# Table split moved to VectorE and GpSimd, and no attention work for a unit past the last

### What is the reference?

```python
# first block: attention over the 1024 pixels, 8 heads of 32, with a position bias
xn   = (x - mean) / sqrt(var + EPS) * gamma
q, k, v = split(einsum('oc,bcn->bon', w_qkv, xn))
bias = cpb_bias(32, w0, b0, w1, b1, w2, b2)   # a 3-layer network of relative positions
attn = softmax(q @ k * scale + bias)           # exact row maximum taken off first
x    = w_out @ (attn @ v) + x
# second block, on the tokens
t = t + attention_with_rotary_term(layernorm(t), W, b)
t = t + sinkhorn_top_k_experts(layernorm(t), gate_weight, experts)
```

### What does the change do?

In the setup, ScalarE writes only the fp32 table, and VectorE copies it piece by piece to fp16. The mirrored table is split by GpSimd alone, at the start of the token phase, into another part of the bias buffer; the eight stores of the halves are issued at chunk 1 and no longer ahead of all chunks. Both attentions leave out the row maxima, loads of queries, keys and values, and moves of maxima that belong to a unit past the last; the final waits count accordingly.

```diff
                             if kind == 0 and u == 1:
+                                tables.mirror(sp)
...
-                        if kind == 0:
-                            tables.high(act)
...
                         if kind == 1:
                             early.fill(pool)
+                        else:
+                            tables.split(pool)
...
-                        else:
-                            tables.low(dve)
...
-                    early_jobs.append([(u, *EARLY[i])] if EARLY[i] and n < NU * KTU else [])
-                    late_jobs.append([])
-                    if n < NU * KTU:
-                        late_jobs[n] += ([(u - 1, MH)] if i == 0 else []) + [(u, *LATE[i])]
+                    early_jobs.append([(u, *EARLY[i])] if EARLY[i] and u < NU else [])
+                    late_jobs.append([(u - 1, MH)] if i == 0 and u <= NU else [])
+                    if u < NU:
+                        late_jobs[n].append((u, *LATE[i]))
...
-                                if u % NC == 0:
+                                if u % NC == 0 and q + 1 < NG:
...
-                                move_maxima(sp, u + 1, job_at[(u + 1, MH)] + 1)
+                                if u + 1 < NU:
+                                    move_maxima(sp, u + 1, job_at[(u + 1, MH)] + 1)
...
-                    step_jobs.append(([(u - 1, MH)] if i == 0 else []) + [(u, 2 * i), (u, 2 * i + 1)])
+                    step_jobs.append(([(u - 1, MH)] if i == 0 and u <= NU else []) +
+                                     ([(u, 2 * i), (u, 2 * i + 1)] if u < NU else []))
...
-                m_high = zf[0:H, 0:SIDE * SIDE].bitcast(F16)[:, 0:SIDE * SIDE]
+                m_high = zf[0:H, H * ZU * W // 2:H * ZU * W // 2 + SIDE * SIDE].bitcast(F16)[:, 0:SIDE * SIDE]
...
-                    sp.wait_ge(net_act, NETL)
+                    sp.wait_ge(tab_half, NR)
                     sp.dma_start(tdram, tab_h).then_inc(tab_out, 16)
...
-                            if layer == 2:
-                                nc.scalar.activation(tab_h[:, c * RC:(c + 1) * RC], PS[0:rows, n % 4, 0:RC], ACT.Identity, bias=b_)
...
+                    for c in range(NR):
+                        dve.wait_ge(net_act, 2 * NR + c + 1)
+                        nc.vector.tensor_copy(tab_h[:, c * RC:(c + 1) * RC], tab[:, c * RC:(c + 1) * RC]).then_inc(tab_half, 1)
...
-            def high(act):
-                nc.scalar.copy(m_high, mirrored).then_inc(mir_high, 1)
-
-            def low(dve):
-                dve.wait_ge(mir_high, 1)
-                nc.vector.tensor_tensor(m_low, mirrored, m_high, ALU.subtract).then_inc(mir_low, 1)
+            def split(pool):
+                nc.gpsimd.tensor_copy(m_high, mirrored).then_inc(mir_high, 1)
+                pool.wait_ge(mir_high, 1)
+                nc.gpsimd.tensor_tensor(m_low, mirrored, m_high, ALU.subtract).then_inc(mir_low, 1)
...
+            def mirror(sp):
                 sp.wait_ge(mir_low, 1)
                 for s, half in enumerate((m_high, m_low)):
...
             def window(sp, r):
                 if r == 0:
                     sp.wait_ge(win_out, 16 * BP)
-                    sp.wait_ge(mir_out, 128)
...
             def turn(sp, n):
...
+                if n == 0:
+                    sp.wait_ge(mir_out, 128)
```

More of the change, by code:

```diff
@@ L103, in build @@
         NCH = B * NC
-        Tables = namedtuple("Tables", "high low spread window turn")
+        Tables = namedtuple("Tables", "split spread mirror window turn")
         Early = namedtuple("Early", "rooms scratch sems jobs after load_tables load_tokens fill product reduce move loaded")
@@ L261, in _ @@
                                 sp.dma_start(x1_dram[b, :, :, tok], xin[:, (u + 2) % XR]).then_inc(x_stored[(u + 2) % XR], 16)
+                            if kind == 0 and u == 1:
+                                tables.mirror(sp)
                             if kind == 0 and 0 <= u < ROWS:
@@ L719, in _ @@
                             for n in range(2):
-                                sp.wait_ge(stk[n], LOADS * (NG // 2))
-                                sp.wait_ge(v_in[n], 16 * (NG // 2))
-                                sp.wait_ge(m_in[n], 16 * HG * (NU // 2))
+                                sp.wait_ge(stk[n], LOADS * (NG // 2 - 1 + n))
+                                sp.wait_ge(v_in[n], 16 * (NG // 2 - 1 + n))
+                                sp.wait_ge(m_in[n], 16 * HG * (NU // 2 - 1 + n))
                         @block.tensor
@@ L1061, in _ @@
                                     load_group(sp, q + 1, (b0 + (q + 1) // G) % B, (q + 1) % G)
-                                if u % UB == 0:
+                                if u % UB == 0 and bb + 1 < NB:
                                     if bb >= 1:
@@ L1080, in _ @@
                                 sp.wait_ge(out_st[n], 16 * (NB // 2))
-                                sp.wait_ge(stk[n], LOADS * (NG // 2))
-                                sp.wait_ge(v_in[n], 16 * (NB // 2))
-                                sp.wait_ge(m_in[n], 16 * HG * (NU // 2))
+                                sp.wait_ge(stk[n], LOADS * (NG // 2 - 1 + n))
+                                sp.wait_ge(v_in[n], 16 * (NB // 2 - 1 + n))
+                                sp.wait_ge(m_in[n], 16 * HG * (NU // 2 - 1 + n))
                         @block.tensor
@@ L1236, in setup @@
                 mirrored = bass.AP(queries, SIDE * SIDE - 1, [[queries.shape[1], H], [-1, SIDE * SIDE]])
-                m_high = zf[0:H, 0:SIDE * SIDE].bitcast(F16)[:, 0:SIDE * SIDE]
-                m_low = zf[0:H, 0:SIDE * SIDE].bitcast(F16)[:, SIDE * SIDE:2 * SIDE * SIDE]
+                m_high = zf[0:H, H * ZU * W // 2:H * ZU * W // 2 + SIDE * SIDE].bitcast(F16)[:, 0:SIDE * SIDE]
+                m_low = zf[0:H, H * ZU * W // 2:H * ZU * W // 2 + SIDE * SIDE].bitcast(F16)[:, SIDE * SIDE:2 * SIDE * SIDE]
                 tab_h = keys[0:H, 2 * N:4 * N].bitcast(F16)[:, 0:SIDE * SIDE]
@@ L1254, in setup @@
                 net_in, w_in, g_in, cst_in, e_in = (ssem(n) for n in ("net_in", "w_in", "g_in", "cst_in", "e_in"))
-                net_mm, net_act, net_dve = ssem("net_mm"), ssem("net_act"), ssem("net_dve")
+                net_mm, net_act, net_dve, tab_half = ssem("net_mm"), ssem("net_act"), ssem("net_dve"), ssem("tab_half")
                 centring, g_scaled, w_mid, w_high, w_low = (ssem(n) for n in ("centring", "g_scaled", "w_mid", "w_high", "w_low"))
@@ L1269, in setup @@
                 block = blk.enter_context(nc.Block())
-                NETL = 3 * NR
                 @block.sync
@@ L1397, in _ @@
                                     in1=wd[:, 0, k, cols], op0=ALU.mult, op1=ALU.subtract).then_inc(w_low, 1)
+                    for c in range(NR):
+                        dve.wait_ge(net_act, 2 * NR + c + 1)
+                        nc.vector.tensor_copy(tab_h[:, c * RC:(c + 1) * RC], tab[:, c * RC:(c + 1) * RC]).then_inc(tab_half, 1)
                 blk.close()
-                reset([net_in, w_in, g_in, cst_in, e_in, net_mm, net_act, net_dve, centring, g_scaled, w_mid, w_high, w_low, tab_out,
+                reset([net_in, w_in, g_in, cst_in, e_in, net_mm, net_act, net_dve, tab_half, centring, g_scaled, w_mid, w_high, w_low, tab_out,
                        e_out, e_high, e_low, x_in])
-            def high(act):
-                nc.scalar.copy(m_high, mirrored).then_inc(mir_high, 1)
-            def low(dve):
-                dve.wait_ge(mir_high, 1)
-                nc.vector.tensor_tensor(m_low, mirrored, m_high, ALU.subtract).then_inc(mir_low, 1)
+            def split(pool):
+                nc.gpsimd.tensor_copy(m_high, mirrored).then_inc(mir_high, 1)
+                pool.wait_ge(mir_high, 1)
+                nc.gpsimd.tensor_tensor(m_low, mirrored, m_high, ALU.subtract).then_inc(mir_low, 1)
             def spread(sp):
@@ L1433, in turn @@
                              ).then_inc(mir_in, 16)
-            return Tables(high, low, spread, window, turn)
+            return Tables(split, spread, mirror, window, turn)
         for kind, attention in enumerate((attention_first, attention_keys_first)):
```

### What does the profiler show before the change?

The page is one execution under the profiler, slowest core; times in us unless marked ns, Lnnn a source line. Parts: engine busy times, 40 slices in busy tenths (PEclk is TensorE's granted clock), DMA queues, the critical chain, the costliest instruction groups (busy, mean ns, idle before and its releaser), DMA issues. The chain is left out here.

```text
span 2894.5 us, 47510 instructions
## 1 busy us (share of the span) xinstructions
PE 2541.5 (88%) x18598; PEld 867.1 (30%) x18598; DVE 2021.5 (70%) x3096; ACT 1403.8 (48%) x2558; POOL 1971.0 (68%) x767
## 2 busy tenths in 40 slices
PE   7899999999999999969889999999999999761265
PEld 2564222222222222235542222222222222240145
DVE  3475787787787877857876777777777777578144
ACT  4345555555555555523335555555555555440012
POOL 2123888888888888854447888878878878630763
PEclk8899999999999999989999999999999999875567
DMA  3994212222212312259764222233222232260337
GB/s 73 230 234 142 49 49 49 74 66 52 49 49 70 71 49 52 49 165 303 233 213 102 48 63 48 63 88 70 63 48 63 63 88 55 89 190 7 94 122 244
DMA packets 239568, 284.13 MB, mean 98 GB/s; under 512 B 65014, under 2 KB 172790, under 8 KB 236014
## 3 DMA queue, kind: packets, MB, share of 16 engines
q1 hardware_dynamic: 228848, 255.85, 33.0%
q0 software_dynamic: 6144, 16.85, 1.9%
q10 hardware_dynamic: 4352, 8.39, 0.8%
HBM read 171.32 MB, written 110.47 MB: 97 GB/s over the span
## 5 line engine op out<-in xcount | busy, mean ns | idle before, releaser
L849 POOL TENSOR_TENSOR room_af<-room_af 128x2048 f32<-128x2048 f32 x160 | 725.4, 4534 | 163.9 <-ACT room_af L821 149.7
L1197 POOL TENSOR_TENSOR bias<-bias 128x2048 f32<-128x2048 f32 x160 | 724.6, 4529 | 147.9 <-ACT bias L1169 134.0
L984 DVE TENSOR_REDUCE row_min_kf<-PS 128x1 f32<-128x1024 f32 x532 | 627.5, 1220 | 269.5 <-PE PS L976 268.0
L631 DVE CUSTOM_DVE_ANT_0 PS<-PS,bias 128x1024 f32<-128x1024 f32 x532 | 644.2, 1241 | 164.3 <-PE PS L619 147.6
L1169 ACT ACTIVATE bias<-PS 128x512 f32<-128x512 f32 x1024 | 557.2, 597 | 411.9 <-PE PS L1095 410.9
L821 ACT ACTIVATE room_af<-PS 128x512 f32<-128x512 f32 x1024 | 555.7, 595 | 397.3 <-PE PS L743 397.3
L1095 PE MATMUL PS<-stacks_kf 128*128 128x512 f16 x2048 | 532.9, 383 | 8.4 <-PEq L87 8.3
L736 PE MATMUL PS<-QS_af,KS_af 128*128 128x512 f16 x1024 | 333.8, 387 | 11.2 <-PEq L87 4.5
L1095 PEld LDWEIGHTS PS<-stacks_kf 128*128 128x128 f16 x2048 | 157.1, 97 | 448.8 <-ACT bias L1169 292.1
L769 PE MATMUL PS<-room_af,V_af 128*32 128x512 f32 x2048 | 272.8, 605 | 0.3 <-ACT room_af L821 0.3
L1115 PE MATMUL PS<-bias,V_kf 128*32 128x512 f32 x2048 | 272.7, 605 | 0.0
(11 more groups left out here) (183 smaller groups left out, 2874.8 us busy)
## 6 DMA issues: line engine op xcount, KB each, us to landing
stacks_kf<-query_key_halves SPq DMA_DIRECT2D x119, 256.0 KB, 7.3
query_key_halves<-bias SPq DMA_DIRECT2D x32, 768.0 KB, 4.3
query_key_halves<-room_af SPq DMA_DIRECT2D x32, 512.0 KB
KS_af<-query_key_halves SPq DMA_DIRECT2D x51, 256.0 KB, 4.7
QS_af<-query_key_halves SPq DMA_DIRECT2D x51, 256.0 KB, 6.9
V_kf<-values SPq DMA_DIRECT2D x9, 1024.0 KB, 10.7
V_af<-values SPq DMA_DIRECT2D x17, 512.0 KB, 8.8
stacks_kf<-query_key_halves SPq DMA_DIRECT2D x68, 128.0 KB, 9.4
```

The source lines that it names most:

```text
L631: nc.vector.tensor_tensor_reduce(out=max_ps[n % len(max_ps)], in0=max_ps[n % len(max_ps)], in1=bias_h[:, g * HG + j, z:z + N], scale=-1.0, ...
L849: nc.gpsimd.tensor_tensor(acc[:, u % 2], so_far, prob[:, n % PR], ALU.add).then_inc(acc_ok, 1)
L984: nc.vector.tensor_reduce(row_min[:, m:m + 1], max_ps[n % len(max_ps)], AX.X, ALU.min).then_inc(max_read, 1)
L1197: nc.gpsimd.tensor_tensor(acc[:, u % 2], so_far, prob[:, n % PR], ALU.add).then_inc(acc_ok, 1)
```

### What were the times without the change?

| what | value |
|---|---|
| median of 3 runs | 2887.66 us (2886.77 to 2892.99) |
| profiled execution, its own time | 2896.32 us |
| its span in the profile | 2894.5 us |
| busy: TensorE, VectorE, ScalarE, GpSimd | 88%, 70%, 48%, 68% of the span |
| granted TensorE clock, mean | 0.937 |
| TensorE busy, 1210 to 1220 us (end of the first attention) | 9.58 of 10 us |
| TensorE busy, 2470 to 2480 us (end of the second attention) | 10.00 of 10 us |
| DMA share, 60 to 70 and 100 to 110 us (first token phase) | 0.86 and 1.06 |

### What was expected?

The prediction took TensorE, 94 to 100% busy, to bound the attentions' ends, and GpSimd to become chunk 0's wait. 5 + 9 = 14 us off 2887.7 gave 2873.7, predicted as 2874 us, 2865 to 2882 in eight cases of ten.

### Faster or slower?

The kernel needs nearly the same time, 0.28% less.

The changed kernel takes 2882.55 us (median of 16 runs, 2873.76 to 2887.46), the kernel before in the same comparison 2890.26 us (16 runs, 2884.69 to 2894.13). The ratio is 0.9972, with a 95% interval of 0.9963 to 0.9981: some 8 us faster. The profiled execution took 2885.93 us, its span is 2884.0 us. Both profiled executions lie above the median of their kernel, by 6.1 us before and 3.4 us after, so the 10.5 us between the two spans overstate the gain.

A forecast was written before the change was run, and what follows sets the result against it.

The forecast's parts named there:

- the setup and the first chunk: Before the attentions: fp16 table ready sooner and GpSimd starting chunk 0 sooner; 5 us together, 4 of them from the setup.
- The ends, 9 of 11.4 us: Ends of both attentions: 40 matmuls dropped in each, 5.0 and 6.4 us of TensorE's path; 9 us counted as gain.
- The loss of the filler, 2.4 us: Ends of both attentions: without matmuls between the scores, TensorE partly waits for ScalarE's exponentials, so 9 of 11.4 us count.
- The earlier start of the token phase, 4 us: Setup: nine of ScalarE's eighteen table passes go, 4.6 us, VectorE's last copy adds 0.6; phase starts some 4 us earlier.
- GpSimd as the new wait of chunk 0: First chunk: GpSimd's table cast and subtraction, 4.7 and 9.0 us, keep it busy until about 71; chunk 0 5 us earlier.
- I expect the 5 us to survive: After chunk 0: memory queues, nearly full, also start 4 us earlier, so the 5 us lead should last.
- The forecast of a slower kernel: Strongest opposite case, whole kernel: slow reversed read by GpSimd and no gain at the ends, 2896 us; slower given 0.03.
- The reversed read that takes GpSimd twice as long: Table split, half of the slower case: GpSimd needs 27 us and is free at 84.6 instead of 75.85 us.
- That the ends give little because ScalarE paces them: Ends of the attentions, other half of the slower case: ScalarE paces them, so the dropped matmuls give nothing.

### Why was the prediction too optimistic?

The forecast was 14 us, 5 from the setup and the first chunk and 9 from the ends of the attentions; 8 us were measured. The main cause is the second term: the ends brought 2.5 us, because TensorE did not pace them. GpSimd's additions of the exponentials end last there, and the change leaves them as they are.

- **The ends, 9 of 11.4 us: the step that failed.** The prediction took TensorE's 94 to 100% busy time for proof that its work is the path, and so priced 80 dropped matmuls at almost their full duration. With the leaving out of unit 32 alone the kernel took 0.9993 of the time before (0.9984 to 1.0003), and the last two units of the attentions (from ScalarE's copy of unit 29 to GpSimd's last rescaling) shortened by 0.75 and 1.79 us. GpSimd adds up the exponentials of each unit in five additions of 4.53 us, and TensorE's last sums must wait for the fifth. That addition came earlier by just these 0.75 and 1.79 us, and the sums still waited for it, 1.06 us in the first attention and 1.85 us in the second. Before the change it ended within 0.1 us of TensorE's last weighing in the first attention, and in the second the sums waited 2.19 us for it. With four of the last unit's five additions cut to a fraction, the stretches shortened by another 1.25 and 2.06 us. With two more PSUM banks for the scores of the second attention's last unit instead, TensorE was done 4 us earlier and waited 5.28 us for GpSimd, and nothing was won. So GpSimd's chain is what ends last; behind it stands the turn of the two score banks, through which TensorE waits for ScalarE in each step, 0.39 us in the first attention and 0.34 us in the second.
- **The loss of the filler, 2.4 us: mis-sized.** The prediction did name the filler that keeps TensorE busy between the scores, but priced its loss at 2.4 us for both attentions. In the kernel with unit 32 left out alone, TensorE's waits for ScalarE's exponentials in the two ends grew by 6.8 us (0.3 to 3.9 us, and none to 3.2 us). A step of the first attention took 3.32 us with and without the dropped matmuls, and in the second one a step shrank by 0.07 us after 0.6 us of matmuls had gone. In the first attention this is read from the traces alone; more banks were not tried there.
- The 0.75 us of the first attention are two shorter waits of GpSimd for ScalarE's exponentials (2.79 to 2.36 us and 1.24 to 0.92 us). The 1.79 us of the second attention are not TensorE's either: two of GpSimd's rescalings ahead of its last addition had waited 1.2 us each for VectorE's reciprocals, and these waits go when VectorE has no row extrema left; 0.7 us went into a longer wait of GpSimd for ScalarE.
- **The earlier start of the token phase, 4 us: mis-sized.** The store of the table came 2.5 us earlier against ScalarE's first pass (9.30 to 6.78 us). ScalarE's nine passes did not shrink to half: TensorE, with two matmuls for each piece that start 0.37 us apart, sets 0.74 us a piece, and nine take 6.34 us instead of 4.6.
- **GpSimd as the new wait of chunk 0: right, with smaller prices.** The cast of the table took 3.49 us and not 4.7, the subtraction 7.00 and not 9.0. The prices for each element came from operations of 512 elements, and these hold a part that does not grow with the size: a subtraction takes 1157 ns for 512 elements and 2126 ns for 1024, which by estimate makes 7.7 us for 3969. The other 0.7 us stay open; the table has 8 partitions and not 128. So chunk 0 came 6.6 us earlier against ScalarE's first pass, not 5.
- **"I expect the 5 us to survive": the size is right, the way is not, and so the hit is partly luck.** With the change to the setup alone the kernel took 0.9982 of the time before (0.9971 to 0.9992), some 5 us. But of the 6.6 us at chunk 0, 2.7 were lost by the first row extremum, where TensorE and VectorE waited longer for transfers at a DMA share over one, and about 2.3 us came back behind it, where TensorE kept its full clock with the new split. Which part of the setup's change brings how much is open: the copy of the table by VectorE alone gained 0.4 us and the split by GpSimd alone 3.4 us, with intervals some 6 us wide.
- The forecast of a slower kernel had two halves. The reversed read that takes GpSimd twice as long did not come: the split took 10.5 us, not 27. That the ends give little because ScalarE paces them came in large part, with GpSimd last and ScalarE's turn close behind.

The Trainium skill, "GPSIMD Engine Reference", section "Performance versus the Vector engine", gives 4497 ns for an addition of 2048 fp32 elements; the trace agrees, with a mean of 4535 ns for the first attention's additions in the changed kernel. The Trainium skill, "Trainium Kernel Development and Optimization", section "Performance Expectations", calls matmul busy time a bad metric for how close a kernel is to roofline, because matmuls are pipelined. No run here measures that distance, but as a measure of what paces a stage it failed too, with TensorE busy for 10.00 of 10 us in a stretch from which 6.4 us of matmuls could go for 1.8 us.

### What carries over to other kernels?

An engine that is busy all the time is not thereby the one that ends the stage: look up what the last instruction of the stage waited for. Here the last sums waited for GpSimd already before the change, by 2.19 us in the second attention, and that one row said more of the gain than the busy share. And follow a lead to the first wait for a transfer before counting it: here 6.6 us of lead were 3.9 us there.

### What did the runs show of the hardware that was not expected?

- TensorE fell to its lower clock in places that no change had touched or meant to. With only the table's copy moved to VectorE, the granted clock was 0.50 between 136 and 140 us, after the wait for the first transfers. In the changed kernel's profile the last sums of the first attention took 4.36 us, at a granted clock of 0.79 and 0.78 in the two windows of 4 us around them, where three other profiles, whose TensorE code there is the same, show 2.76 to 2.78 us.
- GpSimd read the table backwards, on 8 partitions, at 0.88 ns an element in the cast and 1.76 ns in the subtraction; forward, over 512 elements on 128 partitions, it took 1.19 and 2.26 ns.
